# Pairs of token tiles for unit 6, moved loads of the token tiles, and warm products in a fused attention and feed-forward layer

## The edit

Unit 6 is projected as unit 4 is: Q and K first on tiles 12 and 13, then on tiles 14 and 15, 256 tokens at a time, and V on all four. The loads of tiles 4 to 8 are issued when the first half of head 1's weights has landed, not when Q of unit 0 has been copied. The load of tile 13 moves behind the turn of V of unit 3 and of the weighted sums of unit 2, to the loads of tiles 14 and 15. The steps of the tables for tiles 4, 13, 14 and 15 move by one to six steps (tile 6's root by one). Four more products on constants stand ahead of the first projection. On VectorE, in unit 2 alone, the weighted sums of a step are normalized ahead of the copy of the projection. The loop in GpSimd's program issues the same four loads in an order of its own: both halves of head 0, then both of head 1, as before.

```diff
@@ -76,24 +76,24 @@
             (2, 3): (6, 0), (2, 4): (6, 1), (2, 6): (7, 0), (2, 7): (7, 1)}
 
 
-X_FIRST = {(1, 4): 4, (1, 8): 5, (2, 0): 6, (2, 1): 7, (2, 4): 8, (2, 6): 9,
-           (3, 0): 10, (3, 4): 11, (4, 0): 12, (4, 6): 13, (5, 0): 14, (5, 2): 15}
-X_SECOND = {(1, 4): 4, (1, 8): 5, (2, 0): 6, (2, 2): 7, (2, 5): 8, (2, 7): 9,
-            (3, 1): 10, (3, 5): 11, (4, 1): 12, (4, 7): 13, (5, 0): 14, (5, 3): 15}
-X_NORM = {(1, 6): 4, (1, 11): 5, (2, 2): 6, (2, 4): 7, (2, 7): 8, (2, 11): 9,
-          (3, 3): 10, (3, 7): 11, (4, 3): 12, (4, 9): 13, (5, 2): 14, (5, 5): 15}
-
...
+X_FIRST = {(1, 5): 4, (1, 8): 5, (2, 0): 6, (2, 1): 7, (2, 4): 8, (2, 6): 9,
+           (3, 0): 10, (3, 4): 11, (4, 0): 12, (4, 11): 13, (5, 1): 14, (5, 4): 15}
+X_SECOND = {(1, 5): 4, (1, 8): 5, (2, 0): 6, (2, 2): 7, (2, 5): 8, (2, 7): 9,
+            (3, 1): 10, (3, 5): 11, (4, 1): 12, (4, 11): 13, (5, 2): 14, (5, 5): 15}
+X_NORM = {(1, 7): 4, (1, 11): 5, (2, 2): 6, (2, 4): 7, (2, 7): 8, (2, 11): 9,
+          (3, 3): 10, (3, 7): 11, (4, 3): 12, (5, 1): 13, (5, 4): 14, (5, 7): 15}
+
...
 
 
 def done_at(i, k):
 
     if i in (0, 2):
         return k - 9 if k >= 9 else None
-    if i in (1, 4):
+    if i in (1, 4, 6):
         return {5: 0, 7: 1, 11: 2}.get(k)
     return k // 4 if k % 4 == 3 else None
 
@@ -404,7 +404,7 @@
             for t in range(4):
                 load_x(t)
 
-            e.wait_ge(qkv_copied, 1)
+            e.wait_ge(ld_w[0][1], 16)
             for t in range(4, 9):
                 load_x(t)
             turn_v(1)
@@ -416,13 +416,12 @@
             turn_tokens(9)
             turn_v(2)
             turn_att(1)
-            load_x(13)
             turn_tokens(10)
             turn_tokens(11)
             turn_v(3)
             turn_att(2)
-            load_x(14)
-            load_x(15)
+            for t in range(13, NT):
+                load_x(t)
             turn_tokens(12)
             turn_tokens(13)
             turn_v(4)
@@ -490,10 +489,9 @@
 
 
             e.wait_ge(ld_x[0][1], 16)
-            load_head(0, 0, ld_w[0][0])
-            load_head(0, 1, ld_w[1][0])
-            load_head(1, 0, ld_w[0][1])
-            load_head(1, 1, ld_w[1][1])
+            for h in range(2):
+                for hh in range(2):
+                    load_head(h, hh, ld_w[hh][h])
             e.wait_ge(ld_const, 16)
             for i in range(NU + 1):
                 if i >= 1:
@@ -655,22 +653,23 @@
                 if t == 7:
                     ins.then_inc(qkv_done)
 
-            def project_fifth(k):
-
-
+            def project_pairs(i, k):
+
+
+                _, b = UNITS[i]
                 m = 2 if k >= 8 else (k // 2) % 2
-                g = 12 + m
+                g = 3 * i + m
                 o, n = (0, 512) if k >= 8 else (256 * (k // 4), 256)
                 if k in (0, 2, 8):
                     e.wait_ge(qkv_copied, g - 1)
-
                 if k in (0, 4):
-                    e.wait_ge(xd_moved[0], moved(k // 2))
-                    e.wait_ge(xd_moved[1], moved(k // 2 + 1))
+                    t = 4 * b - PE_TILES + k // 2
+                    e.wait_ge(xd_moved[0], moved(t))
+                    e.wait_ge(xd_moved[1], moved(t + 1))
                 cs = range(4 * (k - 8), 4 * (k - 8) + 4) if k >= 8 else \
                     range(8 * (k % 2), 8 * (k % 2) + 8)
                 for c in cs:
-                    ins = part(bank(qkv_bank(g)), m, c, 16384, n, o)
+                    ins = part(bank(qkv_bank(g)), m, c, 8192 * b, n, o)
                 if k in (5, 7, 11):
                     ins.then_inc(qkv_done)
 
@@ -735,11 +734,15 @@
                 token_transposes(g)
 
 
-            for j in range(8):
-                e.matmul(bank(0, 256), sid, cbuf[:, 0:512].bitcast(BF16),
-                         start=True, stop=True)
+            def warm(n):
+                for j in range(n):
+                    e.matmul(bank(0, 256), sid, cbuf[:, 0:512].bitcast(BF16),
+                             start=True, stop=True)
+
+            warm(8)
             token_transposes(4)
             token_transposes(5)
+            warm(4)
             project_first()
             for i in range(1, NU + 1):
                 for k in range(steps(i)):
@@ -756,8 +759,8 @@
                             t, f = LN_STEPS[i, k]
                             token_transposes(2 * t + f)
                         continue
-                    elif i == 4:
-                        project_fifth(k)
+                    elif i in (4, 6):
+                        project_pairs(i, k)
                     elif i < NU:
                         project(i, k)
                     else:
@@ -966,10 +969,14 @@
             x_norm(3)
             for i in range(NU + 1):
                 for k in range(steps(i)):
+                    if i == 2:
+                        for n, u in av_at(i, k):
+                            norm_att(n, u)
                     if i < NU and done_at(i, k) is not None:
                         copy_projection(i, done_at(i, k))
-                    for n, u in av_at(i, k):
-                        norm_att(n, u)
+                    if i != 2:
+                        for n, u in av_at(i, k):
+                            norm_att(n, u)
                     if (i, k) in X_FIRST:
                         x_first(X_FIRST[i, k])
                     if (i, k) in X_NORM:
```

More of the change, by code:

```diff
@@ L76 @@
             (2, 3): (6, 0), (2, 4): (6, 1), (2, 6): (7, 0), (2, 7): (7, 1)}
-X_FIRST = {(1, 4): 4, (1, 8): 5, (2, 0): 6, (2, 1): 7, (2, 4): 8, (2, 6): 9,
-           (3, 0): 10, (3, 4): 11, (4, 0): 12, (4, 6): 13, (5, 0): 14, (5, 2): 15}
-X_SECOND = {(1, 4): 4, (1, 8): 5, (2, 0): 6, (2, 2): 7, (2, 5): 8, (2, 7): 9,
-            (3, 1): 10, (3, 5): 11, (4, 1): 12, (4, 7): 13, (5, 0): 14, (5, 3): 15}
-X_NORM = {(1, 6): 4, (1, 11): 5, (2, 2): 6, (2, 4): 7, (2, 7): 8, (2, 11): 9,
-          (3, 3): 10, (3, 7): 11, (4, 3): 12, (4, 9): 13, (5, 2): 14, (5, 5): 15}
[L86 to L89, removed]
+X_FIRST = {(1, 5): 4, (1, 8): 5, (2, 0): 6, (2, 1): 7, (2, 4): 8, (2, 6): 9,
[4 more added lines that the diff above has]
+          (3, 3): 10, (3, 7): 11, (4, 3): 12, (5, 1): 13, (5, 4): 14, (5, 7): 15}
+X_ROOT = {(1, 6): 4, (1, 10): 5, (2, 2): 6, (2, 4): 7, (2, 7): 8, (2, 9): 9,
+          (3, 2): 10, (3, 6): 11, (4, 2): 12, (5, 0): 13, (5, 3): 14, (5, 6): 15}
+X_HALF = {(1, 7): 4, (1, 11): 5, (2, 2): 6, (2, 5): 7, (2, 8): 8, (2, 11): 9,
+          (3, 3): 10, (3, 7): 11, (4, 3): 12, (5, 1): 13, (5, 4): 14, (5, 7): 15}
 def done_at(i, k):
```

## What the kernel has to compute

```python
x = x + layernorm(attention(layernorm(x)))     # 16 heads of 128, causal, S = D = 2048
x = x + layernorm(ffn(layernorm(x)))           # x W^T, plus 2 of 8 rank-16 experts

qkv = x @ w_qkv                                # per head: Q, K and V of 128 columns
scores = q k^T / sqrt(128), masked to the past
out = softmax(scores) @ v;  out @ w_out
```

## The kernel as it stood

| what | before |
|---|---|
| time, median of 3 runs | 1443.54 us |
| lowest of these | 1442.38 us |
| profiled execution: its own time | 1443.64 us |
| its span, slowest core (core 7) | 1442.1 us |
| spans of the 8 cores | 1433.0 to 1442.1 us |
| TensorE busy (matmul) | 1398.6 us, 97% |
| VectorE, ScalarE, GpSimd busy | 568.2, 528.2, 160.7 us |

### Profiler output for the unedited kernel

One profiled execution on the slowest core, in us unless ns is written; L12 is line 12 of the kernel. 1 busy time (PEld: TensorE's weight loads), 2 busy tenths in 40 slices (PEclk: granted clock), 3 DMA queues, 4 the chain that ended last, 5 costly groups with the idle time before them and its releaser, 6 DMA issues.

```text
span 1442.1 us, 26350 instructions; the slowest of 8 cores (1433.0 to 1442.1 us)
## 1 busy us (share of the span) xinstructions
PE 1398.6 (97%) x8636; PEld 730.4 (51%) x8636; DVE 568.2 (39%) x1299; ACT 528.2 (37%) x901; POOL 160.7 (11%) x321
## 2 busy tenths in 40 slices
PE   4889999999999999999999999999999999999997
PEld 3655555555555555555555554554444444444443
DVE  4674232223232232322222332214353447566664
ACT  4545534434533534444345333452122122222222
POOL 1011111111101111111111022211000000000000
PEclk9999999999999999999999999999999999999999
DMA  9894714405414224144144148669931263343232
GB/s 198 230 213 77 105 16 67 63 19 67 53 30 59 43 44 63 20 62 63 20 67 59 23 59 109 108 114 174 204 91 62 88 103 89 88 102 118 88 102 89
DMA packets 188018, 124.37 MB, mean 86 GB/s; under 512 B 123376, under 2 KB 173168, under 8 KB 185968
## 3 DMA queue, kind: packets, MB, share of 16 engines
q1 hardware_dynamic: 135200, 79.66, 24.2%
q0 software_dynamic: 52688, 43.03, 21.5%
HBM read 119.67 MB, written 16.78 MB: 95 GB/s over the span
## 4 chain that ended last, share of the span: by engine, by line
PE 92%; DMA 3%; DVE 1%; issue 1%; SPq 1%; ACT 1%; DVEq 0%; POOL 0%; ACTq 0%; POOLq 0%
PE PS L577 42%; PE PS L726 15%; PE PS L834 15%; PE PS L712 8%; PE PS L689 8%; PE PS L584 2%; DMA R<-wqkv 1%; DMA R<-x 1%; DMA R<-R 1%; PE PS L845 1%; PE PS L857 1%; SPq L347 1%; DVE sst L898 0%; PE PS L634 0%; ACT R L1174 0%
## 5 line engine op out<-in xcount | busy, mean ns | idle before, releaser
L577 PE MATMUL PS<-R 128*128 128x512 bf16 x2880 | 719.1, 380 | 0.0
L1174 ACT ACTIVATE R<-PS,cbuf 128x512 bf16<-128x512 f32 (+3 forms) x640 | 384.1, 622 | 500.5 <-PE PS L689 490.8
L577 PEld LDWEIGHTS PS<-R 128*128 128x128 bf16 x2880 | 271.0, 98 | 271.5 <-issue 1.1
L834 PE MATMUL PS<-R 128*128 128x512 bf16 x1024 | 229.7, 379 | 0.0
L726 PE MATMUL PS<-R 128*128 128x512 bf16 x1024 | 223.4, 379 | 0.8 <-DVE R L941 0.7
L689 PE MATMUL PS<-R 128*128 128x512 bf16 (+3 forms) x640 | 202.0, 347 | 1.8 <-ACT R L1174 1.7
L489 POOL TENSOR_TENSOR R<-R,cbuf 128x128 bf16<-128x128 bf16 x256 | 108.5, 427 | 762.9 <-ACT R L1174 762.1
L712 PEld LDWEIGHTS PS<-R 128*128 128x128 bf16 x2176 | 142.1, 98 | 59.9 <-issue 7.5
L712 PE MATMUL PS<-R 128*128 128x129 bf16 x2176 | 165.3, 220 | 4.3 <-DMA R<-R 2.0
L726 PEld LDWEIGHTS PS<-R 128*128 128x128 bf16 x1024 | 99.8, 98 | 119.7 <-issue 1.4
L834 PEld LDWEIGHTS PS<-R 128*128 128x128 bf16 x1024 | 98.9, 98 | 115.0
(11 more groups left out here) (66 smaller groups left out, 565.1 us busy)
## 6 DMA issues: line engine op xcount, KB each, us to landing
R<-x SPq DMA_DIRECT2D x64, 512.0 KB, 7.0
R<-wqkv POOLq DMA_DIRECT2D x32, 768.0 KB, 13.6
out<-R SPq DMA_DIRECT2D x15, 1024.0 KB, 3.9
R<-w_out POOLq DMA_DIRECT2D x16, 512.0 KB, 12.2
R<-weightT POOLq DMA_DIRECT2D x8, 1024.0 KB, 39.8
R<-R SPq DMA_TRANSPOSE x151, 3.0
out<-R SPq DMA_DIRECT2D x4, 256.0 KB, 2.1
R<-ra POOLq DMA_DIRECT2D x1, 544.0 KB, 13.1
```

The costliest lines, as they stand in the source:

```text
L577: ins = e.matmul(to, wbf[:, w:w + 128], R1[:, x:x + 512], start=(c == 0), stop=(c == 15))
L834: e.matmul(to, x2T[t % 2][:, 128 * c:128 * c + 128], wT[:, 2048 * c + 512 * f:2048 * c + 512 * f + 512], start=(c == 0), stop=False)
L1174: e.activation(slot(x)[:, o:512], bank(score_bank(x))[:, o:512], AF.Exp, bias=EBIAS, scale=1.0).then_inc(exp_done)
```

## Expected

TensorE, busy for 97% of the span, was taken to set the time. Waits and lower clock summed to 2.4 + 1.2 + 3.5 + 1.1 = 8.2 us, of which 7 us were taken off: 1436.5 us, range 1431 to 1442 us.

## Timing with the edit

New time over old: 0.9974, so close to no change.

The kernel took 1439.31 us after the change (median), against 1444.1 us before beside it. The ratio is 0.9974, with a 95% interval from 0.9962 to 0.9986: about 4 us faster, where 7 us had been forecast.

A forecast was written before the change was run, and what follows sets the result against it.

The forecast's parts named there:

- The wait in unit 4: Unit 4, TensorE: the 3.46 us wait for turned tiles 10 and 11 goes, plus about 1.1 us of lower clock.
- The wait for the copy of Q in unit 1: Unit 1, TensorE: the 2.37 us wait goes, as VectorE copies Q before tile 4's statistics, moved one step later.
- the sum of 8.2 us: Units 1, 2 and 4 on core 7: 2.4 + 1.2 + 3.5 + 1.1 us gained.
- The swap in unit 2: Unit 2, VectorE: normalization and copy of the projection change places, ending TensorE's wait of 1.21 us.
- The allowance of 1.2 us: Whole kernel: 7 us taken off, not 8.2, for quicker cores and tile 4 sharing DMA engines with head 1's weights.
- Unit 6 by pairs: Unit 6: later tiles found in time, at no cost beyond 256-wide products that run at full rate.
- Warm products: Products on constants ahead of the first projection: may give up to 1 us, counted as nothing.

## Afterwards

### Why the prediction was right in direction and too large

The change made the kernel about 4 us faster (ratio 0.9974); 7 us had been forecast. The main cause of the gain is the load of tile 13, which no longer runs ahead of the DMA transposes of tiles 10 and 11: unit 4, which waits for them, fell from 17.6 to 13.3 us (mean of the cores). With that load put back alone unit 4 took 19.5 us and the kernel 1449.6 us (one execution); with only the early issue of tiles 4 to 8 undone unit 4 stayed at 13.3 us. The main cause of the shortfall is the step by which tile 4's statistics moved back: unit 1 grew by 1.5 us, and with that step alone undone the kernel ran some 3.6 us faster than the change as made.

- **The wait in unit 4: right in kind, half right in cause.** The prediction took 3.5 us of wait and 1.1 us of lower clock off, 4.6 us, sized on core 7. There unit 4 fell by 5.3 us, since the lower clock had cost 1.8 us and not 1.1; the mean of the cores is 4.2 us. The prediction gave the credit to the earlier loads and to tile 13 together. The runs give it to tile 13 alone.
- **The wait for the copy of Q in unit 1: this step failed.** The prediction said "with tile 4's statistics one step later the copy comes first", and counted the 2.4 us as gained. The copy does come first, and its wait is gone. But VectorE runs its instructions in the order of its program: the statistics of tile 4, which had stood ahead of the copy, now stand behind it, with the copy of K between them and the normalization. That chain ends 5.2 us after the copy of Q begins, and the transposes of tile 4, the next thing TensorE does, wait 2.87 us for them. On five of eight cores the clock falls as well. Unit 1 grew from 15.2 to 16.7 us: a loss of 1.5 us where 2.4 us had been counted as gain.
- **The sum was sized on the slowest core.** Two cores before had no such wait at all (unit 1 in 13.6 us), and lost 3.5 us and more. Only cores 4 and 7, where a lower clock had followed waits of 2.0 and 2.4 us, gained about 1 us in unit 1. Core 7 also had both waits in full before: units 1 and 4 took 35.6 us together there, and 31.1 to 33.1 us on the other seven. That core 7's own span fell by 8.3 us, close to the sum of 8.2 us, is luck: 2.1 us of it lie behind unit 6, where the change does nothing.
- **What would have ended that wait:** the same change issues tile 4's load earlier. With tile 4 put back one step earlier, and the load left early, the tile reached VectorE 2.6 us sooner in unit 1 than before, and TensorE waited at most 0.53 us for it: unit 1 took 13.5 us and the kernel ran at 0.9949. So the delayed step undid what the early load had already mended.
- **The swap in unit 2 (1.2 us counted): nothing gained.** The wait of 1.21 us became 0.56 us for a normalization and 0.50 us for a copy that now came later; unit 2 went from 18.4 to 18.6 us (18.2 us with tile 4's step put back). The swap was not undone by itself. Unit 3 was 0.3 us shorter, but it took 13.0 to 13.5 us on average in the variants of the kernel after, so nothing hangs on that.
- **The allowance of 1.2 us for the quicker cores and for sharing the DMA engines with head 1's weights:** no wait for these weights appeared in unit 1 of any core. What came back came on VectorE. A little more, 0.2 us, came in unit 5, where the exponentials now queue on ScalarE with the halves of tiles 13 to 15 (waits for it 2.3 us in all, against 1.6, but a wait of 0.46 us for GpSimd less).
- **Unit 6 by pairs "should find its later tiles in time": right, and it was a condition of the gain.** By pairs it had no wait. Projected whole, with all else of the change, unit 6 waited 2.6 to 3.9 us and the kernel took a ratio of 1.0013: slower than before by about 1.8 us.
- **Warm products:** counted as nothing. Unit 0 took 13.3 us before and 12.9 us after, on average, and from core to core 11.8 to 14.6 us; the longest had a granted clock of 0.80 on average, the shortest 1.00. The products were not taken out by themselves, and the variants, which all have them, took 12.7 to 13.8 us.

### What to carry to other kernels

On an engine that runs its instructions in order, moving the one that blocks behind the one that waits may only move the wait: ask who needs the moved instruction's result, how long its chain is, and when that reader comes. When a change both brings data earlier and moves their use later, do the first alone, since the early data may already end the wait. And take a load out of the way of the transfers that the next stage waits for, while splitting the stage that the load feeds: here either half alone gained nothing.

### What the runs showed of the hardware that was not expected

Waits of the same length had different prices. After 2.87 us of idling core 1 ran the eight transposes of a half tile in 1.01 us at a lower granted clock, and after 2.88 us core 6 ran the same eight in 0.61 us at full clock; the difference over unit 1 was about 1.5 us (15.6 to 15.9 against 17.0 to 17.5 us). A longer wait was not always the dearer one. With the loads of tiles 4 to 8 held back and tile 13 loaded in front again, core 0 (first line) waited 3.45 us in unit 4 and kept the full clock, while core 6 (second line) waited 2.37 us and ran the same 16 products at a lower one:

```profile
100.51 1.91 PE L583 MATMUL PS<-R 128*128 128x256 bf16 x16 [3.45 <-DMA R<-R]
...
97.98 3.54 PE L583 MATMUL PS<-R 128*128 128x256 bf16 x16 [2.37 <-DMA R<-R]
```

And a load of 1 MB issued just ahead of two DMA transposes took about 1 us of the issuing queue, while the two transposes behind it took 8.1 to 11.6 us there instead of 5.5 to 6.0. The first of the two took the difference: 5.0 to 8.2 us with the load ahead of it, 1.7 to 1.9 us without.
